# Four-layer graph network on one core: one word per group for the conditional stores, eight count buffers, and a split that reads four blocks a step

## The chip, the core and the metric

The kernel runs on one core of one Trainium2 chip. The metric is the device time of one launch in microseconds (us), the median of repeated runs, lower is better. The profile is one execution recorded by the hardware profiler.

## What is computed

The reference puts four graph layers over one graph of N = 3125 nodes with D = 128 features and E = 103125 edges (`src`, `dst`, given sorted by `dst`, each edge of one of 64 types). Each layer is followed by `x = layernorm(x + layer(x))`:

```python
x = _layernorm(x + _L0_gnn_ref(x, edge_index, ...))   # attention, 4 heads
x = _layernorm(x + _L1_gnn_ref(x, edge_index, ...))   # mean over neighbours, two linear maps
x = _layernorm(x + _L2_gnn_ref(x, edge_index, ...))   # 3 rounds of x + sum over neighbours, two linear maps
x = _layernorm(x + _L3_gnn_ref(x, ..., edge_type_64))  # 3 hops with attention over typed edges
```

Only two things of it matter here. The first three layers need, for each pair of nodes, how many edges run between them: a table of counts of 3125 x 3125. And that table is made by the kernel itself, from the list of edges, ahead of the layers.

## The kernel before, in words

The work goes in stages, each a block that all five engines enter and leave together. The stages ahead of the layers are these three.

`sort_edges` sorts the edges into NB = 100 buckets. A bucket is one of W = 25 windows of 128 head nodes and one of Q = 4 quarters of QC = 782 tail nodes. GpSimd (POOL in the profile) scatters the edges into their sorted places with 806 indirect DMAs, and VectorE (DVE) makes small tables beside that. Two of them, `k.bucket_of` and `k.ends_bucket`, say of each of NG = 368 groups of edges which bucket it belongs to and whether it is that bucket's last group (lines 528 to 533).

`count_pairs` goes through the 368 groups. A group holds JC = 3 chunks of 128 edges. For each group VectorE writes one 0/1 matrix of heads (line 685) and three of tails (line 688), two buffers deep; TensorE (PE) multiplies them in six matmuls, three for each half of 391 columns (line 729), and adds them in PSUM to one running sum over all groups, which is never cleared; ScalarE (ACT) copies the two halves of the running sum into one of four buffers `cum` (line 745); and GpSimd stores that buffer to `d.cum[1 + bucket]` if the group is the last of its bucket (line 647). For this GpSimd reads two registers from SBUF in each step (lines 643 and 644), waits until both halves are copied (`copied`, the wait of line 645 with the `sem_inc` of line 646), works out the address, and issues a DMA with a condition. Where the condition is 0, the DMA instruction runs and moves nothing. ScalarE writes a buffer again when its DMA of four steps ago has counted up `cum_out[b]`. `ring` (lines 83 to 100) unrolls such a loop by its number of buffers; its branch is line 97. A block 0 of zeros is stored ahead of the first bucket (lines 640 and 625). After its 368 steps VectorE makes rows for a later layer (lines 691 to 701), which SyncE (SP) stores.

`split_counts` takes the running sums apart, 25 steps of one window each, three buffers deep. SyncE loads five neighbouring blocks of `d.cum`, the last one of the window before and the four of this window (line 775); VectorE subtracts them shifted by one block, in one instruction of 3128 columns (line 805), and sums the rows to the degree (line 807); TensorE transposes the result in 25 pieces, ScalarE copies the pieces from PSUM (line 832), and GpSimd stores both the counts (line 784) and the transposed counts (line 787). The loads have one DMA queue (SP's) and the stores another (POOL's), and both queues feed the same 16 DMA engines. A load into a buffer waits for the subtraction of three steps ago.

What sets the order around the change is code alone: each engine runs its list of instructions in order, and semaphores hold an instruction until another engine has counted up.

Of the kernel before, what the change touches and what calls it, by code (L numbers as in the profile page):

```python
# [4 lines left out]
F32 = mybir.dt.float32  # L5
# [42 lines left out]
NR = 4  # L48
NG = (-(-(E + W * (P - 1)) // P) + (Q - 1) * W + (JC - 1) * NB) // JC
NG = -(-NG // NR) * NR  # L50
# [176 lines left out]
def sort_edges(nc, p, d, k):  # L227

    with ExitStack() as ctx:  # L229
# [43 lines left out]
        end_row = m.sb("end_row", [P, NI])  # L273
        block_at = m.sb("block_at", [P, NBK])
# [111 lines left out]
        def _(dve):  # L386
# [184 lines left out]
def count_pairs(nc, d, k):  # L571

    with ExitStack() as ctx:
# [14 lines left out]
        zero = m.sb("zero", [P, QC])  # L588
# [17 lines left out]
        cleared = m.sem("cleared")  # L606
        copied = m.sem("copied")
        cum_out = [m.sem(f"cum_out{b}", pool_dma=True) for b in range(4)]
# [7 lines left out]
        def _(sp):  # L616
# [7 lines left out]
            sp.wait_ge(cleared, 1)  # L624
            sp.dma_start(d.cum[0, :, :], zero[:, :]).then_inc(tables_out, 16)
# [9 lines left out]
            sp.wait_ge(tables_out, 16 * (6 + 2 * HR if rest else 5 + HR))  # L635

        @block.gpsimd
        def _(pool):
            nc.gpsimd.iota(tail_i[:, :], [[1, QC]], base=0, channel_multiplier=0).then_inc(iota_written, 1)  # L639
            nc.gpsimd.memset(zero[:, :], 0.0).then_inc(cleared, 1)  # L640
# [8 lines left out]
            for b in range(4):  # L649
                pool.wait_ge(cum_out[b], 16 * (NG // 4))  # L650

# [83 lines left out]
        def _(act):  # L735
# [10 lines left out]
            ring(act, NG, 4, step)  # L746


def split_counts(nc, d, k):
# [3 lines left out]
    with ExitStack() as ctx:  # L753
        m = Core(nc, ctx, "split")
        cum = [m.sb(f"cum{b}", [P, QC + NC]) for b in range(B)]
# [4 lines left out]
        padding_set = m.sem("padding_set")  # L760
        cnt_ready = m.sem("cnt_ready")
# [33 lines left out]
        def _(dve):  # L795
            for b in range(B):
                nc.vector.memset(cnt[b][:, NC:NP], 0.0).then_inc(padding_set, 1)

            def step(t, b, kk):
                dve.wait_ge(cum_in[b], (kk + 1) * 16)  # L800
                if used(kk):
# [3 lines left out]
                nc.vector.tensor_tensor(cnt[b][:, 0:NC], cum[b][:, QC:QC + NC], cum[b][:, 0:NC], ALU.subtract).then_inc(cnt_ready, 1)  # L805
# [5 lines left out]
        def _(pe):  # L811
            pe.wait_ge(padding_set, B)
# [12 lines left out]
        def _(act):  # L825
            def step(t, b, kk):
                if used(kk):
# [1145 lines left out]
def build(nc, p, out, debug=None):  # L1973
    Core.ended = []
    with ExitStack() as ctx:
# [21 lines left out]
        d.cum = nc.dram_tensor("cum", (NB + 1, P, QC), F32).ap()  # L1997
# [11 lines left out]
        with ExitStack() as inner:  # L2009
# [4 lines left out]
            k.bucket_of = mm.sb("bucket_of", [P, NG], I32)  # L2014
# [100 lines left out]
```

## Time and profile before

| what | us |
|---|---|
| median of 3 runs (7817.44 to 7824.94) | 7820.05 |
| the profiled execution's own time | 7820.99 |
| span of its trace, first to last instruction | 7819.3 |
| of it: from the start to GpSimd's first step of the count loop | 1204 |
| the 368 steps of the count loop | 768 |
| the split | 326.0 |
| all that follows | 5513.4 |

A row of the profile's groups reads: line, engine, operation, what is written and from what, how many times; then the time that they took together, the mean of one, and the time that the engine stood idle just before them with what the profile takes to have ended it. Register instructions of an engine's sequencer (loads of a register, arithmetic on registers, branches) are no busy time of the engine; they are listed by line with the letter q behind the engine. So an engine that looks idle may have a sequencer at work.

### The profile page before, as it was taken

The page shows a single profiled execution, that of the slowest core. Times are in us where ns is not written, and L with a number is a line of the kernel's source. Part 1 is how long each engine was busy: PE and PEld are TensorE (multiplying, and loading weights), DVE is VectorE, ACT ScalarE, POOL GpSimd, SP SyncE. Part 2 cuts the span into 40 slices and gives each one's busy share as a digit, 9 for nine tenths or more (in the row PEclk, how much of TensorE's full clock was granted, in tenths as well). Part 3 has the DMA queues.
Part 4 walks back from the last instruction along what each step waited for, and adds up shares of the span by engine and source line. Part 5 has one row for each costly group of instructions (what it writes and reads, how often), then busy time and mean ns, then how long its engine had stood idle before and what let it go on. Part 6 is the DMA issues. An engine that isn't in the chain of part 4 may idle for free. (4 is left out here: it accounts for less than half of the span.)

```text
span 7819.3 us, 121927 instructions
## 1 busy us (share of the span) xinstructions
PE 5229.6 (67%) x27793; PEld 3303.7 (42%) x27793; DVE 4169.0 (53%) x9590; ACT 2850.5 (36%) x5543; POOL 3346.2 (43%) x3810
## 2 busy tenths in 40 slices
PE   8200006666332068787688699998799997899995
PEld 4100002222331033333344566666566665666664
DVE  9200006777547999891200555555555554555555
ACT  0000004444223268680000354444444444444443
POOL 2777770000110000000000577776677774777773
PEclk9555558889666589998899899999899998999998
DMA  0000001111983212126576465666665666565665
GB/s 17 2 2 2 2 2 60 59 58 41 361 329 124 103 63 68 52 66 221 187 258 224 119 133 132 132 133 106 136 132 132 132 132 103 134 133 132 132 133 87
DMA packets 714234, 893.91 MB, mean 114 GB/s; under 512 B 127578, under 2 KB 611664, under 8 KB 694800
## 3 DMA queue, kind: packets, MB, share of 16 engines
q1 hardware_dynamic: 578976, 599.10, 28.5%
q0 software_dynamic: 129968, 291.21, 14.5%
q10 hardware_dynamic: 5184, 2.38, 0.1%
q8 instruction: 43, 0.70, 0.0%
q14 instruction: 63, 0.52, 0.0%
HBM read 658.44 MB, written 341.12 MB: 128 GB/s over the span
## 5 line engine op out<-in xcount | busy, mean ns | idle before, releaser
L1721 POOL DMA_INDIRECT hop_tail_rows<-nodes,hop_tail_at x2568 | 2436.2, 949 | 2992.2 <-DVE hop_tail_at L1865 2214.4
L1906 DVE TENSOR_TENSOR hop_rt<-hop_tail_rows,hop_ps_rel 128x512 f32<-128x512 f32 x642 | 441.5, 688 | 1014.0 <-DMA hop_tail_rows<-nodes,hop_tail_at 987.9
L339 POOL DMA_INDIRECT slots<-sort_rec,sort_pos_i x806 | 777.7, 965 | 376.9 <-issue 245.3
L1811 ACT COPY hop_rtT<-hop_ps_rtT 128x512 f32<-128x512 f32 x642 | 376.3, 586 | 1364.2 <-PE hop_ps_rtT L1740 1357.2
L1770 PEld LDWEIGHTS hop_ps_sum<-hop_rt,hop_exT 128*128 128x128 f32 x5136 | 676.6, 192 | 317.1 <-issue 301.2
L1783 PE MATMUL hop_ps_logit<-hop_right,hop_left 128*128 128x256 f32 x2568 | 726.0, 405 | 0.0
L1763 PE MATMUL hop_ps_right<-hop_rtT,graph_kw 128*128 128x512 f32 x1284 | 712.7, 637 | 1.4 <-ACT hop_rtT L1811 1.4
L1770 PE MATMUL hop_ps_sum<-hop_rt,hop_exT 128*128 128x129 f32 x5136 | 683.0, 275 | 6.1 <-ACT hop_exT L1816 6.1
L1251 PE MATMUL asum_ps<-asum_e_all,asum_lhs 128*99 128x416 f32 (+3 forms) x1600 | 574.9, 502 | 153.5 <-DVE asum_e_all L1214 153.5
L729 PE MATMUL count_acc<-count_tail_hot,count_head_hot 128*128 128x391 bf16 x2208 | 496.4, 372 | 265.8 <-ACT count_cum L745 220.7
L1823 ACT ACTIVATE hop_ex<-hop_ps_logit,hop_neg_max 128x256 f32<-128x256 f32 x1284 | 539.8, 472 | 313.8 <-DVE hop_neg_max L1895 304.9
L708 PE MATMUL count_acc<-all_zerosb 128*128 128x391 bf16 x2 | 0.8, 510 | 899.8 <-PEq L229 899.8
L1344 PE MATMUL agg_ps<-agg_cnt,agg_rows 128*128 128x512 f32 (+1 forms) x1400 | 546.8, 554 | 47.1 <-DMA agg_cnt<-cnt 39.3
L1740 PE MATMUL hop_ps_rtT<-all_ident,hop_rt 128*128 128x128 f32 x2568 | 419.4, 286 | 206.4 <-DVE hop_rt L1906 197.2
L1783 PEld LDWEIGHTS hop_ps_logit<-hop_right,hop_left 128*128 128x128 f32 x2568 | 434.9, 189 | 179.0 <-issue 145.7
L745 ACT COPY count_cum<-count_acc 128x391 f32<-128x391 f32 x736 | 344.6, 487 | 419.9 <-DMA cum<-count_cum 272.7
L1921 DVE SCALAR_TENSOR_TENSOR hop_state<-hop_state,hop_scale,hop_ps_sum 128x129 f32<-128x129 f32 x1284 | 444.3, 346 | 64.1 <-PE hop_ps_sum L1770 30.9
L656 DVE CAST count_tail<-count_tail_i 128x782 f16<-128x782 int32 x1 | 1.1, 1081 | 889.9 <-POOL count_tail_i L639 889.9
L1887 DVE TENSOR_REDUCE hop_tile_max<-hop_ps_logit 128x2 f32<-128x512 f32 x642 | 439.9, 685 | 45.4 <-PE hop_ps_logit L1783 31.9
L1740 PEld LDWEIGHTS hop_ps_rtT<-all_ident,hop_rt 128*128 128x128 f32 x2568 | 281.9, 142 | 426.9 <-DVE hop_rt L1906 362.4
L1251 PEld LDWEIGHTS asum_ps<-asum_e_all,asum_lhs 128*99 128x99 f32 (+1 forms) x1600 | 229.1, 153 | 498.2 <-DVE asum_e_all L1214 234.9
L729 PEld LDWEIGHTS count_acc<-count_tail_hot,count_head_hot 128*128 128x128 bf16 x2208 | 199.8, 105 | 562.4 <-ACT count_cum L745 443.9
(424 smaller groups left out, 8934.8 us busy)
## 6 DMA issues: line engine op xcount, KB each, us to landing
cum<-count_cum POOLq DMA_DIRECT2D x368, 391.0 KB
agg_cnt<-cnt SPq DMA_DIRECT2D x75, 1562.5 KB, 8.4
state<-hop_state SPq DMA_DIRECT2D x642, 129.0 KB, 2.7
hop_kinds<-type_rows SPq DMA_DIRECT2D x642, 128.0 KB
hop_left<-left SPq DMA_DIRECT2D x1284, 64.0 KB
split_cum<-cum SPq DMA_DIRECT2D x25, 1955.0 KB
hop_tail_rows<-nodes,hop_tail_at POOLq DMA_INDIRECT x2568
cntT<-split_cntT POOLq DMA_DIRECT2D x25, 1600.0 KB, 14.6
```

The lines of the kernel that those rows point to most:

```text
L339: pool.indirect_dma_start(d.slots, bass.IndirectOffsetOnAxis(ap=pos_i[:, j:j + 1], axis=0), rec[:, j, :].bitcast(I32), None).then_inc(scat ...
L729: mm = nc.tensor.matmul(acc[:, c, 0:QH], head_hot[b][:, j, :], tail_hot[b][:, j, c * QH:(c + 1) * QH], start=False, stop=False, skip_group ...
L1251: mm = nc.tensor.matmul(ps[0:rows, (0 if h < 3 else 4) + c, 0:QC], lhs[b][:, at:at + rows], e[h][:, c * QC:(c + 1) * QC], start=first and ...
L1344: nc.tensor.matmul(ps[:, c, 0:at.stop - at.start], rows[b][:, :], cnt[b][:, at], start=start, stop=stop, skip_group_check=True).then_inc(s ...
L1721: pool.indirect_dma_start(tail_rows[b][:, j, :], None, table_rows, bass.IndirectOffsetOnAxis(ap=tail_at[b][:, j:j + 1], axis=0)).then_inc( ...
L1740: mm = nc.tensor.transpose(ps_rtT[:, j * P:(j + 1) * P], rt[s.slot(6)][:, j, 0:D], k.ident[:, :])
L1763: nc.tensor.matmul(ps_right[:, :], kw[:, :], rtT[s.slot(2)][:, :], start=True, stop=True).then_inc(right_summed, 1)
L1770: mm = nc.tensor.matmul(ps_sum[s.slot(SUMS)][:, u // 2, (u % 2) * MW:(u % 2 + 1) * MW], exT[s.slot(2)][:, j * P:(j + 1) * P], rt[s.slot(6) ...
L1783: mm = nc.tensor.matmul(ps[:, at], left[s.slot(6)][:, u, :], right[s.slot(2)][:, at], start=False, stop=(u == HS - 1), skip_group_check=True)
L1823: act_ex = nc.scalar.activation(ex[s.slot(2)][:, at], ps_logit[s.slot(2)][:, at], ACT.Exp, bias=neg_max[s.slot(2)][:, u:u + 1])
L1906: nc.vector.tensor_tensor(rt[s.slot(6)][:, :, 0:D], tail_rows[s.slot(6)][:, :, :], ps_rel[:, :].rearrange("p (j f) -> p j f", f=D), ALU.mu ...
L1921: nc.vector.scalar_tensor_tensor(state[b][:, u, :], was, scale[b][:, u:u + 1], ps_sum[s.slot(SUMS)][:, u // 2, (u % 2) * MW:(u % 2 + 1) * MW],
```

## The change

- The two tables become one. `sort_edges` writes the bucket and the end flag into two rows of floats and then one word for each group, bucket + 128 x flag, into `k.group_word` (one more VectorE instruction on 368 columns). GpSimd reads one register in each step and takes the bucket as `word & 127` and the flag as `word >> 7`.
- `cum` has eight buffers, not four, and the loops of ScalarE and GpSimd are unrolled by eight. NG, rounded up to a multiple of eight, stays at 368.
- The store goes to `d.cum[bucket]`, without the block of zeros ahead. The memset of that block and its store go. `d.cum` is declared with 128 blocks.
- The split loads four blocks a step. The block that came from the window before is kept in SBUF instead: ScalarE copies the last block of each window into one of three buffers `edge`, ahead of its copies of that step; a first `edge` of zeros stands for the window before the first. VectorE subtracts in two instructions, of 782 columns (from `edge`) and of 2346 columns, with a wait of its own between them. The load into a buffer waits for `edge_ready` too.

The core of the diff:

```diff
@@ sort_edges
-                c.link(nc.vector.tensor_copy(k.bucket_of[:, r * n:(r + 1) * n], row.rearrange("p (g j) -> p g j", j=JC)[:, :, 0]))
+                c.link(nc.vector.tensor_copy(bucket_row[:, r * n:(r + 1) * n], row.rearrange("p (g j) -> p g j", j=JC)[:, :, 0]))
...
-                c.link(nc.vector.tensor_tensor(k.ends_bucket[:, r * n:(r + 1) * n], row.rearrange("p (g j) -> p g j", j=JC)[:, :, 0],
+                c.link(nc.vector.tensor_tensor(ends_row[:, r * n:(r + 1) * n], row.rearrange("p (g j) -> p g j", j=JC)[:, :, 0],
                                                steps[:, r * n:(r + 1) * n], ALU.is_equal))
+            c.link(nc.vector.scalar_tensor_tensor(k.group_word[:, :], ends_row[:, :], 128.0, bucket_row[:, :], ALU.mult, ALU.add))
@@ count_pairs
-        cum = [m.sb(f"cum{b}", [P, QC]) for b in range(4)]
+        cum = [m.sb(f"cum{b}", [P, QC]) for b in range(CUMS)]
...
-            sp.wait_ge(cleared, 1)
-            sp.dma_start(d.cum[0, :, :], zero[:, :]).then_inc(tables_out, 16)
...
-                to = pool.value_load(k.bucket_of[0:1, bass.ds(t, 1)], min_val=0, max_val=NB - 1)
-                last = pool.value_load(k.ends_bucket[0:1, bass.ds(t, 1)], min_val=0, max_val=1)
+                word = pool.value_load(k.group_word[0:1, bass.ds(t, 1)], min_val=0, max_val=127 + NB)
+                to, last = word & 127, word >> 7
                 pool.wait_ge(copied, (t + 1) * 2)
                 pool.sem_inc(k.issue, 1)
-                pool.dma_start(d.cum[1:NB + 1, :, :][bass.ds(to, 1), :, :].rearrange("s p f -> p (s f)"), cum[b][:, :], cond=last).then_inc(cum_out[b], 16)
-            ring(pool, NG, 4, step)
+                pool.dma_start(d.cum[bass.ds(to, 1), :, :].rearrange("s p f -> p (s f)"), cum[b][:, :], cond=last).then_inc(cum_out[b], 16)
+            ring(pool, NG, CUMS, step)
@@ split_counts
             def load(t, b, kk):
                 if used(kk):
                     sp.wait_ge(cnt_ready, t - B + 1)
+                    sp.wait_ge(edge_ready, t - B + 1)
                 sp.dma_start(cum[b][:, :].rearrange("p (s f) -> p s f", f=QC),
-                             d.cum[bass.ds(t * Q, Q + 1), :, :].rearrange("s p f -> p s f")).then_inc(cum_in[b], 16)
+                             d.cum[bass.ds(t * Q, Q), :, :].rearrange("s p f -> p s f")).then_inc(cum_in[b], 16)
@@ VectorE, step t of the split
                 dve.wait_ge(cum_in[b], (kk + 1) * 16)
+                if used(kk) or b:
+                    dve.wait_ge(edge_ready, t)
...
-                nc.vector.tensor_tensor(cnt[b][:, 0:NC], cum[b][:, QC:QC + NC], cum[b][:, 0:NC], ALU.subtract).then_inc(cnt_ready, 1)
+                nc.vector.tensor_tensor(cnt[b][:, 0:QC], cum[b][:, 0:QC], edge[(b - 1) % B][:, :], ALU.subtract).then_inc(first_ready, 1)
+                dve.wait_ge(first_ready, t + 1)
+                nc.vector.tensor_tensor(cnt[b][:, QC:NC], cum[b][:, QC:NC], cum[b][:, 0:NC - QC], ALU.subtract).then_inc(cnt_ready, 1)
@@ ScalarE, step t of the split
+                act.wait_ge(cum_in[b], (kk + 1) * 16)
+                if used(kk):
+                    act.wait_ge(first_ready, t - B + 2)
+                elif b == B - 1:
+                    act.wait_ge(first_ready, 1)
+                nc.scalar.copy(edge[b][:, :], cum[b][:, NC - QC:NC]).then_inc(edge_ready, 1)
                 if used(kk):
                     act.wait_ge(cntT_out[b], kk * 16)
```

Where ScalarE's list changes order is the split. Its first three steps before are these rows (`split6_cntT` is the transposed result, `split6_ps` the PSUM tile, and the names in brackets are the semaphores waited for):

```order
L824 UNCONDITIONAL_BRANCH [waits barrier_Pool_Activation_PE_DVE_SP_release]
L832 COPY split6_cntT0<-split6_ps 128x512 [waits split6_turned] x6
L832 COPY split6_cntT0<-split6_ps 128x128 [waits split6_turned]
L832 COPY split6_cntT1<-split6_ps 128x512 [waits split6_turned] x6
L832 COPY split6_cntT1<-split6_ps 128x128 [waits split6_turned]
L832 COPY split6_cntT2<-split6_ps 128x512 [waits split6_turned] x6
L832 COPY split6_cntT2<-split6_ps 128x128 [waits split6_turned]
```

Now the copy into `edge` stands at the head of each step, behind all copies of the step before:

```order
L833 UNCONDITIONAL_BRANCH [waits barrier_Pool_Activation_PE_DVE_SP_release]
L841 COPY split6_edge0<-split6_cum0 128x782 [waits split6_cum_in0]
L847 COPY split6_cntT0<-split6_ps 128x512 [waits split6_turned] x6
L847 COPY split6_cntT0<-split6_ps 128x128 [waits split6_turned]
L841 COPY split6_edge1<-split6_cum1 128x782 [waits split6_cum_in1]
L847 COPY split6_cntT1<-split6_ps 128x512 [waits split6_turned] x6
L847 COPY split6_cntT1<-split6_ps 128x128 [waits split6_turned]
L841 COPY split6_edge2<-split6_cum2 128x782 [waits split6_first_ready,split6_cum_in2]
L847 COPY split6_cntT2<-split6_ps 128x512 [waits split6_turned] x6
L847 COPY split6_cntT2<-split6_ps 128x128 [waits split6_turned]
```

So the `edge` of step 1 is made when ScalarE is through with step 0, and VectorE's step 2 waits for it.

## Rows read from the trace of the kernel before

**Rows 1.** Stretches: busy PE, PEld, DVE, ACT, POOL; clock; DMA share, GB/s.
```profile
1204.00:1972.00 768.00, 494.00 (x2200) 198.83 (x2198) 566.71 (x1472) 343.63 (x734) 69.66 (x368) 0.89 0.14 54
1979.90:2305.90 326.00, 121.82 (x625) 115.37 (x625) 170.84 (x53) 89.14 (x175) 53.19 (x50) 0.65 1.00 402
```

**Rows 2.** Waits in the count loop: engine, line, waited for: us, times, longest.
```profile
POOL cum L647 <- ACT count_cum L745: 573.9, 274, 28.8
...
ACT count_cum L745 <- DMA cum<-count_cum: 272.7, 131, 3.7
```

**Rows 3.** Timeline of the count loop: start, length, engine, line, idle before.
```profile
1305.24 0.56 DVE L685 TENSOR_TENSOR count_head_hot<-all_node,count_heads 128x384 bf16<-128x384 bf16 x1 [0.87 <-PE count_acc L729]
...
1305.86 0.99 ACT L745 COPY count_cum<-count_acc 128x391 f32<-128x391 f32 x2 [0.26 <-PE count_acc L729]
...
1306.84 0.54 POOL L647 DMA_DIRECT2D cum<-count_cum  x1 [2.31 <-ACT count_cum L745]
...
1308.27 0.56 DVE L685 TENSOR_TENSOR count_head_hot<-all_node,count_heads 128x384 bf16<-128x384 bf16 x1
1308.61 0.04 POOL L647 DMA_DIRECT2D cum<-count_cum  x1 [1.23 <-issue]
...
1309.70 0.87 ACT L745 COPY count_cum<-count_acc 128x391 f32<-128x391 f32 x2 [2.85 <-DMA cum<-count_cum]
...
1310.47 0.04 POOL L647 DMA_DIRECT2D cum<-count_cum  x1 [1.82 <-ACT count_cum L745]
```

**Rows 4.** Sequencer of POOL by line: count: ns min/median/max.
```profile
L643 POOLq FUSED_REGOPS  x641: 42/158/186, 1174.4 to 1969.5; - x161
...
L644 POOLq TENSOR_LOAD <-prep_ends_bucket x368: 282/290/720, 1174.7 to 1969.8; - x184
L644 POOLq FUSED_REGOPS  x368: 152/153/158, 1175.0 to 1970.1; - x184
...
L644 POOLq ALU_OP  x364: 32/32/49, 1210.6 to 1969.8; - x182
...
L647 POOLq FUSED_REGOPS  x368: 171/171/179, 1203.7 to 1970.5; - x184
...
L647 POOL DMA_DIRECT2D cum<-count_cum x368: 44/44/775, 1204.2 to 1970.9; - x184
```

**Rows 5.** Timeline, POOL alone, across the branch of its loop.
```profile
1402.96 0.04 POOL L647 DMA_DIRECT2D cum<-count_cum  x1 [1.14 <-issue]
1405.20 0.04 POOL L647 DMA_DIRECT2D cum<-count_cum  x1 [2.20 <-ACT count_cum L745]
```

**Rows 6.** POOL's stores in the count loop, all 368 instructions: busy, mean ns.
```profile
L647 POOL DMA_DIRECT2D cum<-count_cum x368 | 69.7, 189 | 726.0 <-ACT count_cum L745 573.9 <-issue 152.1
```

**Rows 7.** DMA queues during the split: packets, MB, share of 16 engines' time.
```profile
q0 software_dynamic: 14000, 81.00, 60.7%
q1 hardware_dynamic: 16400, 50.05, 39.8%
```

**Rows 8.** Split: VectorE's first subtraction, ScalarE's copies, landing of the transposed stores.
```profile
1987.85 3.42 DVE L805 TENSOR_TENSOR split_cnt<-split_cum 128x3128 f32<-128x3128 f32 x1 [7.55 <-DMA split_cum<-cum]
...
L832 ACT COPY split_cntT<-split_ps x175: 271/586/641, 1992.5 to 2295.8; 128x512 f32<-128x512 f32 x150, 128x128 f32<-128x128 f32 x25
...
DMA to landing us min/median/max: 7.3/14.6/24.2
```

**Rows 9.** Timeline at both ends of the count stage.
```profile
1174.68 1.08 DVE L656 CAST count_tail<-count_tail_i 128x782 f16<-128x782 int32 x1 [889.92 <-POOL count_tail_i L639]
...
1965.03 0.26 DVE L701 CAST count_kinds<-count_rec 88x128 bf16<-88x128 f32 x1
...
1970.91 0.04 POOL L647 DMA_DIRECT2D cum<-count_cum  x1 [1.81 <-issue]
```

**Rows 10.** Timeline of VectorE where TensorE held it up.
```profile
1311.56 0.56 DVE L685 TENSOR_TENSOR count_head_hot<-all_node,count_heads 128x384 bf16<-128x384 bf16 x1 [1.72 <-PE count_acc L729]
...
1315.45 0.56 DVE L685 TENSOR_TENSOR count_head_hot<-all_node,count_heads 128x384 bf16<-128x384 bf16 x1
```

More of the change, by code:

```diff
@@ L48 @@
 NR = 4
+CUMS = 8
 NG = (-(-(E + W * (P - 1)) // P) + (Q - 1) * W + (JC - 1) * NB) // JC
-NG = -(-NG // NR) * NR
+NG = -(-NG // CUMS) * CUMS
 NI = NG * JC
@@ L273, in sort_edges @@
         end_row = m.sb("end_row", [P, NI])
+        bucket_row = m.sb("bucket_row", [P, NG])
+        ends_row = m.sb("ends_row", [P, NG])
         block_at = m.sb("block_at", [P, NBK])
@@ L605, in count_pairs @@
         counted = m.sem("counted")
-        cleared = m.sem("cleared")
         copied = m.sem("copied")
-        cum_out = [m.sem(f"cum_out{b}", pool_dma=True) for b in range(4)]
+        cum_out = [m.sem(f"cum_out{b}", pool_dma=True) for b in range(CUMS)]
         block = ctx.enter_context(nc.Block())
@@ L634, in _ @@
                 sp.dma_start(d.type_rows[full * P:NCK, :], kinds[0:rest, full, :]).then_inc(tables_out, 16)
-            sp.wait_ge(tables_out, 16 * (6 + 2 * HR if rest else 5 + HR))
+            sp.wait_ge(tables_out, 16 * (5 + 2 * HR if rest else 4 + HR))
         @block.gpsimd
@@ L639, in _ @@
             nc.gpsimd.iota(tail_i[:, :], [[1, QC]], base=0, channel_multiplier=0).then_inc(iota_written, 1)
-            nc.gpsimd.memset(zero[:, :], 0.0).then_inc(cleared, 1)
             def step(t, b, kk):
-                to = pool.value_load(k.bucket_of[0:1, bass.ds(t, 1)], min_val=0, max_val=NB - 1)
-                last = pool.value_load(k.ends_bucket[0:1, bass.ds(t, 1)], min_val=0, max_val=1)
+                word = pool.value_load(k.group_word[0:1, bass.ds(t, 1)], min_val=0, max_val=127 + NB)
+                to, last = word & 127, word >> 7
                 pool.wait_ge(copied, (t + 1) * 2)
                 pool.sem_inc(k.issue, 1)
-                pool.dma_start(d.cum[1:NB + 1, :, :][bass.ds(to, 1), :, :].rearrange("s p f -> p (s f)"), cum[b][:, :], cond=last).then_inc(cum_out[b], 16)
-            ring(pool, NG, 4, step)
-            for b in range(4):
-                pool.wait_ge(cum_out[b], 16 * (NG // 4))
+                pool.dma_start(d.cum[bass.ds(to, 1), :, :].rearrange("s p f -> p (s f)"), cum[b][:, :], cond=last).then_inc(cum_out[b], 16)
+            ring(pool, NG, CUMS, step)
+            for b in range(CUMS):
+                pool.wait_ge(cum_out[b], 16 * (NG // CUMS))
         @block.vector
@@ L745, in step @@
                     nc.scalar.copy(cum[b][:, c * QH:(c + 1) * QH], acc[:, c, 0:QH]).then_inc(copied, 1)
-            ring(act, NG, 4, step)
+            ring(act, NG, CUMS, step)
 def split_counts(nc, d, k):
@@ L754, in split_counts @@
         m = Core(nc, ctx, "split")
-        cum = [m.sb(f"cum{b}", [P, QC + NC]) for b in range(B)]
+        cum = [m.sb(f"cum{b}", [P, NC]) for b in range(B)]
+        edge = [m.sb(f"edge{b}", [P, QC]) for b in range(B)]
         cnt = [m.sb(f"cnt{b}", [P, NP]) for b in range(B)]
@@ L760, in split_counts @@
         padding_set = m.sem("padding_set")
+        edge_ready = m.sem("edge_ready")
+        first_ready = m.sem("first_ready")
         cnt_ready = m.sem("cnt_ready")
@@ L797, in _ @@
                 nc.vector.memset(cnt[b][:, NC:NP], 0.0).then_inc(padding_set, 1)
+            nc.vector.memset(edge[B - 1][:, :], 0.0).then_inc(padding_set, 1)
+            dve.wait_ge(padding_set, B + 1)
             def step(t, b, kk):
                 dve.wait_ge(cum_in[b], (kk + 1) * 16)
+                if used(kk) or b:
+                    dve.wait_ge(edge_ready, t)
                 if used(kk):
@@ L811, in _ @@
         def _(pe):
-            pe.wait_ge(padding_set, B)
+            pe.wait_ge(padding_set, B + 1)
             def step(t, b, kk):
@@ L1996, in build @@
         d.sub_last = nc.dram_tensor("sub_last", (1, W), I32).ap()
-        d.cum = nc.dram_tensor("cum", (NB + 1, P, QC), F32).ap()
+        d.cum = nc.dram_tensor("cum", (128, P, QC), F32).ap()
         d.cnt = nc.dram_tensor("cnt", (W, P, NC), F32).ap()
@@ L2013, in build @@
             k.sub_last = mm.sb("sub_last", [P, W], I32)
-            k.bucket_of = mm.sb("bucket_of", [P, NG], I32)
-            k.ends_bucket = mm.sb("ends_bucket", [P, NG], I32)
+            k.group_word = mm.sb("group_word", [P, NG], I32)
             k.offset_row = mm.sb("offset_row", [P, NI])
```

1 line of the change is left out of this document (removed).

## The prediction

> **What bounds the kernel now.** I read the stretches first. The change touches two of them, the count loop of 768 us and the split of 326 us [rows 1]; what follows keeps its instructions. In the loop no engine is busy all the time (VectorE 566.71 us of it, TensorE 494.00, ScalarE 343.63), so something that is not counted as busy paces it. The table of waits seems to answer: GpSimd waits 573.9 us for ScalarE's copies, ScalarE 272.7 us for GpSimd's stores [rows 2]. Both can't be the pace. The timeline decides. ScalarE ends its copies at 1306.85 and then stands still until 1309.70, because all four buffers wait for GpSimd. In that standstill GpSimd still takes its time: it issues at 1306.84, at 1308.61 and then at 1310.47, the last one put down to a wait for ScalarE of 1.82 us [rows 3]. But the copies that step needed were done before 1306.85. So GpSimd waits for nothing there, and the 1.86 us from issue to issue is its own sequencer.
>
> The register rows say what it does: two loads from SBUF of 0.290 us, behind each a bundle of range checks (0.158 and 0.153), bundles of 0.042 and 0.171 for addresses, an addition of 0.032, and the store instruction of 0.044 if it moves nothing [rows 4]. That is 1.18 us; the other 0.68 us lies between these and a few smaller instructions, about 0.05 us behind each. Steps that end a turn of the loop take more: 2.24 us from 1402.96 to 1405.20 [rows 5], 0.35 more than one that doesn't, with its usual 1.86 to 1.94. A store that moves data takes up to 0.775 us [rows 4]. **GpSimd's sequencer paces the loop**, at 768/368 = 2.09 us a step.
>
> The next pace below it is VectorE's. Unhindered, two of its steps take 3.03 us (1305.24 to 1308.27 [rows 3]), 1.515 a step, 557 us for 368.
>
> The split is another case. The two queues hold 60.7% and 39.8% of the 16 engines' time [rows 7], over 100% with rounding, at 402 GB/s: the DMA engines are never free. VectorE's 170.84 us and ScalarE's 89.14 us of 326 [rows 1] leave room. **Bytes pace the split.**
>
> **The change part by part.**
>
> *One word in place of two registers.* Out go one load (0.290), one bundle of checks (0.153) and one addition (0.032), with about 0.05 behind each: 0.475 + 0.15 = 0.625 us. In come an AND, one register operation (0.032), and the shift, which the built program bundles with a range check (two operations); one assertion stays as it was. The trace of before has no such bundle on GpSimd. Its cost lies between the 0.042 of a bundle without checks and the 0.158 of one with three operations, two of them checks [rows 4]; I take 0.10, the middle, as it holds one check. With 0.05 behind each that is 0.032 + 0.10 + 0.10 = 0.23 us, so 0.39 a step, and 0.33 to 0.45 by the ends. I take 0.38. Times 368: **-140 us** (-121 to -166).
>
> *Unrolling by eight.* The first four steps ran outside the loop, so there were 91 turns; now there are 45. 46 turns of 0.35 us [rows 5]: **-16 us**.
>
> *Eight buffers.* GpSimd did not wait for copies, so more room ahead of it speeds nothing by itself. It does keep ScalarE ahead now that GpSimd's shortest step (1.86 - 0.38 = 1.48) comes under VectorE's 1.515: 0 us, as long as GpSimd's mean stays above VectorE's. It does: 768 - 156 = 612 us, 1.66 a step, against 557. If it did not, 557 would be the floor.
>
> *Stores beside a busier VectorE.* 368 store instructions took 69.7 us [rows 6]; without the 268 skipped ones at 0.044 the 100 real ones took 0.58 each, up to 0.775 [rows 4]. VectorE was busy 566.71 of 768 us, 74%, and will be 92% of 612. If all 100 took 0.775, that would be +20 us, and 0 is the other end. I take **+5 us**, since most lie near the low end even at 74%. The Trainium skill (SBUF — State Buffer, section "SBUF: two separate sides") says that GpSimd can't write the descriptors of a DMA while VectorE holds the SBUF port that they share, and that the DMA then waits for VectorE's instruction to end. The spread up to 0.775 us may be that; what the rule would cost if it held every store is a rival below.
>
> *The table in the sort.* One more VectorE instruction. VectorE had been idle for 889.92 us when the count stage began [rows 9], behind GpSimd's scatters: 0 us. With that cover gone it would be under 1.1 us, the price of a conversion twice as wide [rows 9].
>
> *The block of zeros.* Its memset and store lie outside the loop, beside the loading of the edges: 0 us. At the loop's other end VectorE's last row was done at 1965.03 and GpSimd's last step at 1970.91 [rows 9]; with eight buffers VectorE is further ahead, so that stays hidden.
>
> *Four blocks for five.* The load queue carries these 25 loads alone, 39.8% of 326 us = 130 us of all engines' time; a fifth of it is 26 us. **-25 us**, with -27 and 0 as ends: 0 if the new waits let the DMA engines run dry.
>
> *The new waits in the split.* ScalarE's copy of 782 columns has no row; a copy of 391 takes about 0.49 (two in 0.99 [rows 3]), so at most 0.99 each, 25 us of ScalarE's free 237. Queued behind it are that step's copies from PSUM, and VectorE's next step waits for it. VectorE's step t needs the `edge` of t-1, which stands behind ScalarE's seven copies of t-2. Those are done some 6 us after their subtraction, and the steps are 13 us apart, so there is a step of slack. The subtraction in two parts adds a wait on VectorE, which is idle half the time: 0 us.
>
> Sum: -140 - 16 + 5 - 25 = -176 us. The profiled execution took 7820.99 us, 0.9 above the median, so about **7645 us**.
>
> **The rivals.**
>
> *The split gains nothing* (10%). The edge chain delays loads just enough to give the bytes back. For it: three engines now turn in one circle where two did. Against it: the step of slack. 7645 + 25 = 7670.
>
> *VectorE and TensorE become the pace* (7%). Where TensorE held VectorE up, two steps took 3.89 us (1311.56 to 1315.45 [rows 10]), 1.95 a step, 716 us, a gain of 52 only: 7820.99 - 52 - 25 = 7744. The granted clock in the loop was 0.89 of 2.4 GHz [rows 1], so TensorE spent time at 1.2 GHz. Against it: these hold-ups follow ScalarE's standstill.
>
> *VectorE holds GpSimd off* (6%). If each of the 100 stores had to wait out VectorE's longest instruction, 0.56 us [rows 3], that is 56 us for my 5: 7696. It is what the rule named above would give at its hardest. The 0.775 as the most seen at 74% speaks against it.
>
> *The register loads are not the pace* (7%). The change then does not do what its word is for. If the copies paced GpSimd, as the table of waits has it, and eight buffers freed nothing, the split alone remains: 7796 (4%). If ScalarE's 272.7 us for stores [rows 2] was the whole tie, the loop falls to VectorE's 557 us: 7820.99 - 211 - 25 = 7585 (3%).
>
> *Lockstep in the split, slower* (3%). ScalarE's `edge` stands behind its copies, these behind the landing of the transposed store of three steps ago, and the next load now waits for `edge` too. If that closed so that one window at a time passes, a step is 8 us to load (1979.90 to 1987.85), 3.4 to subtract, 6 for TensorE and ScalarE, 14.6 for the store to land [rows 8]: 32 us, 25 of them 800, 474 more than now, 7820.99 - 151 + 474 = 8144 us in all. It turns the sign from 19 us a step on (326 + 151 = 477 us). The landing of 14.6, at most 24.2, spread over three buffers, speaks against it.
>
> **How the numbers follow.** The forecast has 67%. Its own ends: -166 - 16 + 0 - 27 = -209 gives 7612, and -121 - 16 + 20 + 0 = -117 gives 7704. I take 7605 to 7710, which holds the first rival, the third, and small misses; the other cases left out are about 17%. A measurement can tell about 0.2%, 16 us, from no change. All cases but lockstep are faster by more than that, 97%; of lockstep's 3% I give 1% to an end that just eats the gain.
>
> **What would show it.** In the profile after: one load of about 0.29 us per step on GpSimd, 368 in all; the loop at about 612 us with ScalarE still waiting for GpSimd's stores, in long standstills, as GpSimd stays the pace; a split near 300 us with the DMA share still at 1.00 and the load queue at 40 MB. If VectorE's matrices come without a gap, the pace was mis-sized; if the DMA share of the split falls below 1, the new waits cost.

## The result, and the profile after

The changed kernel takes 7634.31 us, median of 4 runs (7632.07 to 7640.86); the kernel before took 7818.74 us (7815.78 to 7824.94) beside it. The ratio is 0.9764, with a 95% interval of 0.9748 to 0.9781: faster by 184.4 us. The forecast was 7645. The profiled execution of the changed kernel took 7640.86 us (the slowest of its four), 180.1 less than the profiled one before.

The two stretches of [rows 1], in the changed kernel (columns as there):

```profile
1204.00:1811.50 607.50, 430.53 (x2201) 178.50 (x2199) 563.50 (x1473) 348.26 (x734) 68.86 (x368) 0.99 0.18 68
1819.60:2121.70 302.10, 122.21 (x625) 115.84 (x625) 175.42 (x79) 101.14 (x200) 53.18 (x50) 0.66 1.00 401
```

The count stretch went from 768.0 to 607.5 us with the same 368 stores and as many VectorE instructions (1472 before, 1473 now). VectorE was busy 74% of it and is now busy 93%. The split went from 326.0 to 302.1 us, with the DMA share still at 1.00. These two make 160.5 + 23.9 = 184.4 us; the rest of this execution, mostly what follows the split, took some 4 us longer, so 180.1 us are left.

The instructions of the lines that read the word (L642) and issue the store (L646), by line, over the whole kernel (count: ns min/median/max, first to last start in us):

```profile
L642 POOLq TENSOR_LOAD <-prep_group_word x368: 287/294/705, 1174.4 to 1809.1; - x184
...
L646 POOLq ALU_OP  x368: 32/32/45, 1204.2 to 1810.0; - x184
...
L646 POOL DMA_DIRECT2D cum<-count_cum x368: 44/44/765, 1204.7 to 1810.4; - x184
```

There is one load a step where there were two, and the loads take what they took in [rows 4]; the AND is the 0.032 us of the forecast. From the first to the last store of the loop is 605.7 us; before it was 766.7 (1204.2 to 1970.9 [rows 4]).

The bundle of shift and check alone, in a window that holds just that one:

```profile
L646 POOLq FUSED_REGOPS  x1: 92/92/92, 1502.3 to 1502.3; - x1
```

It takes 0.092 us; the forecast had 0.10, between 0.042 and 0.158.

GpSimd's stores in a piece of the loop (start, length, idle before), to be held against [rows 3]:

```profile
1499.79 0.54 POOL L646 DMA_DIRECT2D cum<-count_cum  x1 [1.83 <-ACT count_cum L744]
1501.18 0.04 POOL L646 DMA_DIRECT2D cum<-count_cum  x1 [0.84 <-ACT count_cum L744]
1502.92 0.04 POOL L646 DMA_DIRECT2D cum<-count_cum  x1 [1.70 <-issue]
1504.38 0.04 POOL L646 DMA_DIRECT2D cum<-count_cum  x1 [1.41 <-ACT count_cum L744]
```

The plain step, from a skipped store to a skipped store, is 1.46 us here (1502.92 to 1504.38), 0.40 less than the 1.86 of [rows 3]. But the step before it took 1.74, and nothing in the list of its instructions was added. The register load in it was slow; a window on that step shows it:

```profile
L642 POOLq TENSOR_LOAD <-prep_group_word x1: 582/582/582, 1501.3 to 1501.3; - x1
```

It took 0.582 us where the median is 0.294. It began 1.5 us behind the start of the real store at 1499.79. This is not in the forecast, and the experiments come back to it.

Who waits in the loop (us, times, longest), as in [rows 2]:

```profile
POOL cum L646 <- ACT count_cum L744: 414.1, 274, 29.5
...
ACT count_cum L744 <- DMA cum<-count_cum: 103.6, 70, 2.0
...
DVE count_head_hot L684 <- PE count_acc L728: 38.1, 80, 1.0
```

The 414.1 us is again GpSimd's own register work put down to ScalarE. The trace shows that directly. Where GpSimd does wait for copies, a gap opens ahead of its semaphore instruction (line 646 before, 645 now), which otherwise begins about 0.045 us behind the register instruction ahead of it. Over the 368 steps such gaps make 0.4 us before and 1.2 us now, all at the start of the loop. ScalarE still waits for stores, so GpSimd is still the pace, but ScalarE waits 103.6 us in place of 272.7, and never longer than 2.0 us. The long standstills of [rows 3] are gone.

The split by line (busy us, mean ns, idle before and its releaser), then its DMA queues and landings, to be held against [rows 7, 8]:

```profile
L847 ACT COPY split_cntT<-split_ps 128x512 f32<-128x512 f32 (+1 forms) x175 | 82.5, 567 | 172.5 <-DMA cntT<-split_cntT 133.9 <-PE split_ps L829 38.3
...
L812 DVE TENSOR_TENSOR split_cnt<-split_cum,split_edge 128x782 f32<-128x782 f32 x25 | 24.3, 973 | 99.5 <-DMA cnt<-split_cnt 93.3 <-DMA split_cum<-cum 5.5 <-PE split_ps L829 0.7
L841 ACT COPY split_edge<-split_cum 128x782 f32<-128x782 f32 x25 | 22.5, 899 | 25.6 <-DMA split_cum<-cum 25.6
```

```profile
q0 software_dynamic: 14000, 81.00, 65.7%
q1 hardware_dynamic: 13200, 40.04, 34.6%
...
cntT<-split_cntT POOLq DMA_DIRECT2D x25, 1600.0 KB, 31.8
```

In the kernel before, VectorE's subtraction was this row:

```profile
L805 DVE TENSOR_TENSOR split_cnt<-split_cum 128x3128 f32<-128x3128 f32 x25 | 85.4, 3417 | 140.0 <-DMA split_cum<-cum 140.0
```

The load queue moved 40.04 MB in place of 50.05, and both queues together still fill the engines. Both queues' bytes fell to 0.924 of what they were (131.05 to 121.04 MB), their packets to 0.895 (30400 to 27200) and the time to 0.927: the time went with the bytes, not with the number of packets. The edge copy takes 0.90 us (at most 0.99 was forecast). What changed is who waits: VectorE waited 140.0 us for loads and now waits 5.5 us for them; VectorE and ScalarE now wait for stores to land (93.3 and 133.9 us), and the transposed store lands in 31.8 us where it landed in 14.6. The loads come sooner and the stores carry the queue.

### The profile page after: what moved, and what is told of

The parts are those of the page before. It is cut to its first block and busy times, and to the rows that moved or that the text cites. A ratio compares the mean times of both kernels' runs of the same rounds, so it can differ in the third digit from the quotient of the medians.

```text
span 7639.2 us, 121432 instructions
## 1 busy us (share of the span) xinstructions
PE 5168.5 (68%) x27793; PEld 3295.1 (43%) x27793; DVE 4178.2 (55%) x9617; ACT 2866.3 (38%) x5568; POOL 3343.5 (44%) x3809
## 5 line engine op out<-in xcount | busy, mean ns | idle before, releaser
L728 PE MATMUL count_acc<-count_tail_hot,count_head_hot 128*128 128x391 bf16 x2208 | 432.4, 332 | 169.3 <-ACT count_cum L744 102.3
## 6 DMA issues: line engine op xcount, KB each, us to landing
cntT<-split_cntT POOLq DMA_DIRECT2D x25, 1600.0 KB, 31.8
```

## The experiments

Each kernel below was timed in five rounds against the kernel before. The theory is the forecast's: GpSimd's register work paces the count loop, bytes pace the split. The rivals are that the buffers made the gain, that the stores or other engines pace the loop, and that the edge chain (ScalarE's copy of a window's last block, and the waits of VectorE and of the loads for it) costs.

**1. Everything but the eight buffers and the body of eight.**

```diff
-CUMS = 8
+CUMS = 4
```

> The changed kernel with four buffers and a loop body of four steps in place of eight. Theory (GpSimd's own register work paces the count loop, the buffers carry nothing): only the 46 loop turns come back, at 0.16 to 0.35 us each, so 168 to 177 us below the kernel before (the changed kernel: 184), ScalarE still stands waiting for stores, and the loads slowed behind a store stay about 86. Rival (the eight buffers carry a good part, since ScalarE waited 273 us for stores in the kernel before): 100 us or more of the gain is lost, so at most 85 us below the kernel before.

Measured: 7661.39 us against 7823.32, ratio 0.9794 (0.9781 to 0.9807), 161.9 us below the kernel before. The loop's stores and, from GpSimd's timeline, four steps around a loop turn with no real store near:

```profile
L646 POOL DMA_DIRECT2D cum<-count_cum x368: 44/44/772, 1204.8 to 1833.7; - x184
```

```profile
1768.79 0.04 POOL L646 DMA_DIRECT2D cum<-count_cum  x1 [1.42 <-ACT count_cum L744]
1770.26 0.04 POOL L646 DMA_DIRECT2D cum<-count_cum  x1 [1.42 <-ACT count_cum L744]
1772.07 0.04 POOL L646 DMA_DIRECT2D cum<-count_cum  x1 [1.77 <-ACT count_cum L744]
1773.60 0.04 POOL L646 DMA_DIRECT2D cum<-count_cum  x1 [1.49 <-ACT count_cum L744]
```

The loop takes 628.9 us, 137.8 less than before: the word's part. The rest, 23.2 us of loop, is more than the theory gave to the turns and far from the rival's 100. The step with the turn (the branch back to the head of the loop) takes 1.81 us, 0.34 over the plain 1.47, and the step behind it 1.53, another 0.06. Slow loads, of more than 0.4 us, were 62 in the loop, where the changed kernel has 85.

**2. The eight buffers and the body of eight alone**, in the kernel before.

```diff
-            ring(pool, NG, 4, step)
+            ring(pool, NG, 8, step)
...
-            ring(act, NG, 4, step)
+            ring(act, NG, 8, step)
```

(and `cum`, `cum_out` and the rounding of NG to 8.)

> The kernel before with eight buffers and a loop body of eight steps, nothing else. Theory: 46 loop turns fewer at 0.2 to 0.35 us, so 9 to 16 us below the kernel before; GpSimd's step stays near 2.05 us and ScalarE's wait for stores stays above 200 us in sum. Rival (buffers were the bound): the wait of 273 us goes and the loop falls to VectorE's 557 us, some 200 us below the kernel before.

Measured: 7786.65 us, ratio 0.9954 (0.994 to 0.9967), 36.7 us below. The loop's stores, and steps around a turn:

```profile
L647 POOL DMA_DIRECT2D cum<-count_cum x368: 44/44/755, 1203.8 to 1932.7; - x184
```

```profile
1855.51 0.04 POOL L647 DMA_DIRECT2D cum<-count_cum  x1 [1.81 <-ACT count_cum L745]
1857.61 0.04 POOL L647 DMA_DIRECT2D cum<-count_cum  x1 [2.06 <-ACT count_cum L745]
1859.47 0.04 POOL L647 DMA_DIRECT2D cum<-count_cum  x1 [1.82 <-ACT count_cum L745]
```

The loop takes 728.9 us, 37.8 less. The rival's 200 is out: ScalarE still waited 219.8 us for stores and the plain step is still 1.86. But the theory's 9 to 16 is out too, and the rows say why. In the kernel before, the step behind the turn of [rows 5] ends here:

```profile
1407.14 0.04 POOL L647 DMA_DIRECT2D cum<-count_cum  x1 [1.90 <-ACT count_cum L745]
```

With four steps in the body a turn costs 0.39 us over a plain step (2.24 against 1.85), and the step behind it 0.09 (1.94); with eight in the body the turn's step takes 2.10 and the one behind it 1.86, so 0.25 and nothing. 91 turns of 0.48 against 45 of 0.25 make 43.7 - 11.3 = 32.4 us. Loads above 0.4 us fell from 29 to 12, which gives another 6.5 (9.7 us over the median before, 3.1 now). Together that is 38.9, for 37.8 measured.

**3. The body of eight with four buffers**, to part the two.

```diff
-                if used(kk):
-                    act.wait_ge(cum_out[b], kk * 16)
+                if used(kk) or b >= 4:
+                    act.wait_ge(cum_out[b % 4], (kk * 2 + b // 4) * 16)
```

(and `cum[b % 4]`, `cum_out[b % 4]` in the store and the copy.)

> The changed kernel with the loop body of eight steps kept but only four buffers, each used twice in a body. It parts the two halves of the step that eight buffers brought together. Theory (the shorter chain of loop turns is the whole of it, the buffers carry nothing): the same as the changed kernel within 5 us, loop 601 to 611 us. Rival (the buffers carry what four buffers with a body of four steps lost, 23 us of loop): loop 620 us or more.

Measured: 7637.81 us, ratio 0.9763 (0.9749 to 0.9776), the changed kernel's time within a few us. The loop's stores and the steps around a turn:

```profile
L646 POOL DMA_DIRECT2D cum<-count_cum x368: 44/44/772, 1205.1 to 1808.6; - x184
```

```profile
1748.98 0.04 POOL L646 DMA_DIRECT2D cum<-count_cum  x1 [1.42 <-ACT count_cum L744]
1750.71 0.04 POOL L646 DMA_DIRECT2D cum<-count_cum  x1 [1.69 <-ACT count_cum L744]
1752.17 0.04 POOL L646 DMA_DIRECT2D cum<-count_cum  x1 [1.41 <-ACT count_cum L744]
```

603.5 us of loop with four buffers, 605.7 with eight: the buffers carry nothing. Against experiment 1 only the body's length differs, and it is worth 25.4 us. The turn's step takes 1.73 (0.27 over plain), the one behind it is plain again.

**4. Sixteen buffers and a body of sixteen.**

```diff
-CUMS = 8
+CUMS = 16
```

> The changed kernel with sixteen buffers and a loop body of sixteen steps: 22 loop turns fewer. Theory (a turn costs GpSimd what its rows around the branch show, 0.15 to 0.35 us with eight steps in the body): 3 to 8 us below the changed kernel. Rival (a turn costs the 0.48 us that it costs with four steps in the body, the slower step behind it counted): 10 us or more. Rival (a longer body makes instruction fetching worse): no gain, or slower.

Measured: 7637.78 us, ratio 0.9765 (0.9752 to 0.9778); loop 605.6 us (1204.2 to 1809.8). No gain: the theory's 3 to 8 us did not come. GpSimd's stores around a turn, then around a step further on in the same body:

```profile
1761.12 0.04 POOL L646 DMA_DIRECT2D cum<-count_cum  x1 [1.42 <-ACT count_cum L744]
1762.94 0.04 POOL L646 DMA_DIRECT2D cum<-count_cum  x1 [1.78 <-ACT count_cum L744]
1764.40 0.04 POOL L646 DMA_DIRECT2D cum<-count_cum  x1 [1.41 <-ACT count_cum L744]
1765.94 0.04 POOL L646 DMA_DIRECT2D cum<-count_cum  x1 [1.50 <-ACT count_cum L744]
...
1779.07 0.04 POOL L646 DMA_DIRECT2D cum<-count_cum  x1 [1.42 <-ACT count_cum L744]
1780.60 0.04 POOL L646 DMA_DIRECT2D cum<-count_cum  x1 [1.49 <-ACT count_cum L744]
```

The turn's step is back at 1.82 to 1.83 where no real store is near, 0.37 over plain, so the 23 turns fewer (22 for 45) saved some 4 us. But two steps within the body, the ones that end at 1765.94 and 1780.60, take 0.08 to 0.09 us more than a plain one in each pass of the body, which over its 23 passes costs some 4 us again, and slow loads rose from 85 to 92 (1.8 us). The changed kernel has no such steps; why the long body has them stays open. What a turn costs is not one number, and it can't be carried from one body to another.

**5. The split alone**, in the kernel before.

```diff
-                             d.cum[bass.ds(t * Q, Q + 1), :, :].rearrange("s p f -> p s f")).then_inc(cum_in[b], 16)
+                             d.cum[1:NB + 1, :, :][bass.ds(t * Q, Q), :, :].rearrange("s p f -> p s f")).then_inc(cum_in[b], 16)
```

(and all else that the change does in `split_counts`.)

> The kernel before with only the split changed: four blocks a step and the copied edge. Theory (the split is paced by bytes): the split falls from 326 to about 302 us, 21 to 27 us below the kernel before, with the load queue at 40 MB in place of 50. Rival (the new chain from ScalarE's edge copy to VectorE's subtraction is the pace, or the gain of the profile came from elsewhere): within 8 us of the kernel before, or slower.

Measured: 7797.23 us, ratio 0.9968 (0.9955 to 0.998), 26.1 us below. Its split (columns as in [rows 1]):

```profile
1980.00:2281.90 301.90, 123.08 (x625) 116.44 (x625) 175.28 (x78) 100.58 (x200) 53.18 (x50) 0.65 1.00 401
```

The split is as long as in the changed kernel, with the load queue at 40.04 MB and the count loop left as it was. The theory holds.

**6. No edge chain**, in the changed kernel.

```diff
-                if used(kk) or b:
-                    dve.wait_ge(edge_ready, t)
...
-                nc.vector.tensor_tensor(cnt[b][:, 0:QC], cum[b][:, 0:QC], edge[(b - 1) % B][:, :], ALU.subtract).then_inc(first_ready, 1)
+                nc.vector.tensor_tensor(cnt[b][:, 0:QC], cum[b][:, 0:QC], edge[B - 1][:, :], ALU.subtract).then_inc(first_ready, 1)
...
-                nc.scalar.copy(edge[b][:, :], cum[b][:, NC - QC:NC]).then_inc(edge_ready, 1)
```

> The changed kernel in which the first block of every window is taken against zeros: the copy of the last block on ScalarE and the three waits for it are gone (the subtraction of the window before is left out). Loads and stores move the same bytes. Theory (the DMA engines pace the split, so the chain of copy and subtraction lies beside transfers): within 6 us of the changed kernel, 178 to 190 us below the kernel before, split 296 to 306 us. Rival (the edge chain now holds part of the split: VectorE's wait of 93 us for the store of the counts is its shadow): the split falls by 15 us or more, to 287 us or less.

Measured: 7639.14 us, ratio 0.9765 (0.9751 to 0.9778), 184.2 us below. Its split, from the first load (columns as in [rows 1]):

```profile
1819.00:2120.90 301.90, 121.47 (x625) 114.83 (x625) 175.36 (x79) 81.82 (x175) 53.18 (x50) 0.65 1.00 401
```

ScalarE has 25 copies and 19 us less to do, and the split is as long as in the changed kernel and moves 401 GB/s as there. The edge chain and its three waits cost nothing that shows. VectorE's and ScalarE's waits for stores are still there without the chain (93.9 and 156.9 us), so they come from the DMA engines' queue.

**7. No range check of the word**, in the changed kernel.

```diff
-                word = pool.value_load(k.group_word[0:1, bass.ds(t, 1)], min_val=0, max_val=127 + NB)
+                word = nc.values_load(k.group_word[0:1, bass.ds(t, 1)], engines=(mybir.EngineType.Pool,), min_val=0, max_val=127 + NB,
+                                      skip_runtime_bounds_check_because="...")
```

> The changed kernel with the range check of the loaded word left out (the bundle of 0.169 us, the assertion of 0.018 us and the gaps beside them, 0.25 us a step in all). Theory (GpSimd's register work is still the pace, VectorE is next): GpSimd's skipped step falls from 1.46 to about 1.21 us, its mean from 1.65 to about 1.42, below VectorE's 1.515, so the loop falls from 606 to between 557 and 580 us, 26 to 49 us below the changed kernel (210 to 235 below the kernel before), and GpSimd now waits for ScalarE's copies. The first load after each store now falls 1.2 us behind it, so some 100 loads of 0.5 us or more. Rival (the loop is already held by the stores or by the other engines): within 5 us of the changed kernel.

Measured: 7583.90 us against 7822.14, ratio 0.97 (0.9686 to 0.9713), 238.2 us below the kernel before and so 54 below the changed one. Its loop by stretch (as [rows 1]), by waits (as [rows 2]) and the stores by line (as [rows 4]):

```profile
1203.00:1760.50 557.50, 429.18 (x2201) 184.68 (x2199) 557.28 (x1469) 355.89 (x734) 66.11 (x368) 1.00 0.18 72
```

```profile
ACT count_cum L745 <- PE count_acc L729: 194.4, 367, 0.6
PE count_acc L729 <- DVE count_tail_hot L688: 126.6, 366, 0.4
```

```profile
L647 POOL DMA_DIRECT2D cum<-count_cum x368: 44/44/697, 1203.7 to 1760.0; - x184
```

VectorE is busy 557.28 of 557.50 us, TensorE waits for VectorE at every step and ScalarE for TensorE, and ScalarE's wait for stores has no row left. The loop is at the floor that the forecast gave for VectorE, 557 us. So register work was still the pace of the changed kernel, and it is gone here. GpSimd now does wait for copies: 189 gaps ahead of its semaphore instruction, 39.9 us in all, where the changed kernel had 1.2. The 100 loads that began 1.13 to 1.72 us behind the start of a real store were all slow, between 0.457 and 0.835 us, as expected from where they fall.

**8. One load for two words**, in the changed kernel.

```diff
-                word = pool.value_load(k.group_word[0:1, bass.ds(t, 1)], min_val=0, max_val=127 + NB)
+                if b % 2 == 0:
+                    _, pair = nc.values_load_multi_w_load_instructions(k.group_word[0:1, bass.ds(t, 2)], (mybir.EngineType.Pool,),
+                                                                       min_val=0, max_val=127 + NB)
+                    words[:] = pair
+                word = words[b % 2]
```

(and `words = []` ahead of the step.)

> The changed kernel in which one register load takes the words of two steps. Theory (the loads lie on the path): 184 loads fewer at 0.29 us and 0.07 us of address work, so GpSimd's mean falls from 1.65 to about 1.45 us, below VectorE's 1.515: the loop falls to between 557 and 580 us, 26 to 49 us below the changed kernel; of the loads only those at the start of the step right behind a store's step or the one after can be slow, some 40 to 60 in place of 86. Rival (a load of two words takes twice as long, so the work of a load is per word): a gain of 13 us or less. Rival (register work isn't the pace): within 5 us of the changed kernel.

Measured: 7600.96 us, ratio 0.9719 (0.9706 to 0.9732), 221.2 us below the kernel before and 37 below the changed one; loop 570.9 us. The load's line:

```profile
L645 POOLq TENSOR_LOAD <-prep_group_word x184: 507/513/1084, 1174.2 to 1772.5; - x184
```

The gain is in the theory's range, but the first rival was half right: a load of two words takes 0.513 us, against 0.588 for two loads. The 46 loads that began 0.86 to 1.13 us behind a real store all took longer than that, 0.59 to 1.08 us and mostly about 1.03; some 40 to 60 were expected.

**9. Both**, shown against experiment 8.

```diff
                     _, pair = nc.values_load_multi_w_load_instructions(k.group_word[0:1, bass.ds(t, 2)], (mybir.EngineType.Pool,),
-                                                                       min_val=0, max_val=127 + NB)
+                                                                       min_val=0, max_val=127 + NB,
+                                                                       skip_runtime_bounds_check_because="...")
```

> The changed kernel with both: one load for two words and no range check of them. Theory (VectorE's 1.515 us a step, with the matmuls behind it, is the next pace): no more than 10 us below the better of the two alone, loop 555 to 575 us, GpSimd standing at the wait for ScalarE's copies. Rival (GpSimd still paces, since the stores' 0.54 us and the loads behind them weigh more than thought): the two savings add, the loop at 540 us or less.

Measured: 7584.64 us, ratio 0.9697 (0.9683 to 0.971), no different from experiment 7; loop 557.0 us, VectorE busy 557.45 of 558.50. The savings don't add: VectorE's floor holds.

**10. The odd steps' words and stores on SyncE**, in the changed kernel.

```diff
+            def step(t, b, kk):
+                if b % 2 == 1:
+                    word = sp.value_load(k.group_word[0:1, bass.ds(t, 1)], min_val=0, max_val=127 + NB)
+                    to, last = word & 127, word >> 7
+                    sp.wait_ge(copied, (t + 1) * 2)
+                    sp.dma_start(d.cum[bass.ds(to, 1), :, :].rearrange("s p f -> p (s f)"), cum[b][:, :], cond=last).then_inc(cum_out[b], 16)
+            ring(sp, NG, CUMS, step)
```

(GpSimd's step returns at once for odd `b`; the semaphores of the odd buffers are SyncE's; each engine waits for its own buffers at the end.)

> The changed kernel in which SyncE reads the words of the odd steps and issues their stores, and GpSimd those of the even steps. Theory (the pace is the engine that reads the words): each has 1.5 to 2.2 us of work for two steps of 1.515 us on VectorE, so both wait for ScalarE's copies and the loop falls to VectorE's pace, 555 to 580 us. Rival (the stores themselves or their landing pace the loop): within 5 us of the changed kernel. Rival (two kinds of DMA issue side by side cost more): above the changed kernel.

Measured: 7581.13 us, ratio 0.9695 (0.9681 to 0.9708), 241.0 us below the kernel before and about 57 below the changed one: with experiment 7, which can't be told from it, the fastest. The loop takes 555.8 us (1204.0 to 1759.8 over both engines), VectorE's floor once more, with every range check in place.

It also settles the slow loads. The loads of SyncE and of GpSimd in this kernel by line, then one of SyncE's alone, and the store of GpSimd ahead of it:

```profile
L629 SPq TENSOR_LOAD <-prep_group_word x184: 262/269/794, 1177.4 to 1757.0; - x184
```

```profile
L654 POOLq TENSOR_LOAD <-prep_group_word x184: 287/292/506, 1175.4 to 1755.5; - x184
```

```profile
L629 SPq TENSOR_LOAD <-prep_group_word x1: 754/754/754, 1499.4 to 1499.4; - x1
```

```profile
1498.26 0.54 POOL L658 DMA_DIRECT2D cum<-count_cum  x1 [3.46 <-ACT count_cum L756]
```

SyncE's load at 1499.4 took 0.754 us, 1.14 us behind a store that GpSimd issued. All 46 of SyncE's loads that began 1.0 to 1.75 us behind a real store of GpSimd took over 0.5 us, and 9 that began 0.75 to 1.0 us behind one of its own did too; the rest took about 0.27. GpSimd's loads fell in neither window in this kernel, and none in the loop took over 0.31 us. The packets of a store run from about 1.1 to 2.25 us behind its start on GpSimd, and from 0.84 to 2.03 on SyncE. So a register load that meets the first part of a store's transfer is held up, whichever of the two engines issued the store. In the last part it hardly is: the 40 loads of GpSimd that began 1.77 to 2.03 us behind a store of SyncE took no longer than the others, and of 23 in the changed kernel that began 1.78 to 1.80 us behind a store of GpSimd, 4 took over 0.4 us.

## Why the prediction was right, point by point

The mechanism was right: GpSimd's register work paced the loop before and, at 1.65 us a step, still did after; of its steps' time, real waits for copies made 0.4 us before and 1.2 us after. Experiments 7 to 10 lighten that work in three ways. The loop follows: the one load for two words takes it to 570.9 us, the others to VectorE's floor of 556 to 557, and both savings together no further. So the total came near, but not every term did. The terms of the sum, from the loop's first store to its last, against what the runs showed:

| term | forecast, us | measured, us | from |
|---|---|---|---|
| one word | -140 | -137.8 | 766.7 to 628.9, experiment 1 |
| unrolling by eight | -16 | -25.4 | 628.9 to 603.5, experiment 3 |
| eight buffers | 0 | +2.2 | 603.5 to 605.7 |
| stores beside a busier VectorE | +5 | -0.8, within the above | 69.7 to 68.9 us for all 368 |
| four blocks for five | -25 | -23.9 | split 326.0 to 302.1 |
| all else | 0 | +4.8 | the rest of the two spans |
| sum | -176 | -180.1 | profiled executions |

**One word** came out near by two errors that cancel, which is luck. The plain step lost 0.39 us, not 0.38 (1.853 to 1.460, medians where no real store is near), some 145 us in 368 steps; but slow loads took some of it back, 15.7 us over the median in experiment 1 against 9.7 before. The forecast had no such term. In the changed kernel they cost 23.1 us: 85 loads of over 0.4 us. 77 of them began 1.30 to 1.53 us behind a real store, and every load that began there was slow; four more began at 1.8 us, and the last four fell beside SyncE's stores at the end of the stage. Before, no load began there. 25 began 1.03 to 1.05 us behind a store and were slow, and the next step's began from 1.9 us on and, but for one of 56, were not. The shorter step moved that next load forward into the transfer.

**Unrolling** is the term that was mis-sized. The step "46 turns of 0.35 us" took one price for all turns, and it took the price against a usual step of "1.86 to 1.94", where 1.94 is itself the slower step behind a turn. The runs show that with four steps in the body a turn cost 0.48 us in the kernel before and 0.40 in experiment 1, the slower step behind it counted, and with eight only 0.25 to 0.27. So each turn that went was worth more, and the 45 that remained became cheaper too. That the sum came within 4 us is in part luck again: this gain was put 9 us too low and the stores' price 5 us too high, and the other four rows gave 10 us back.

**Stores beside a busier VectorE** were priced 5 us too high, and the rival at 7696 is out. In experiment 7 VectorE is never idle, and the 368 stores took 66.1 us, 0.54 for each of the 100 real ones. The Trainium skill (SBUF — State Buffer, section "SBUF: two separate sides") states that GpSimd can't write descriptors while VectorE holds the port they share; here the longest store fell from 0.775 us at 74% VectorE to 0.697 at 100%, and the first packet came 1.11 us behind the store's start in both, so nothing of such a hold shows with this loop's VectorE instructions.

**The split** came as forecast, by bytes, and experiment 6 shows that the edge chain lies beside transfers. The rivals of no gain and of lockstep are out. So are the other two on the loop: VectorE waited only 38.1 us for TensorE, so TensorE did not become the pace (7744), and experiments 1 to 3 show that the register work carried the loop's gain and the buffers none of it (7796, 7585). That the transposed store's landing doubled, beyond the 24.2 us that was the most before, was not foreseen; it did no harm, as the split fell by its bytes all the same.

**What would show it** held but for one sign. The long standstills of ScalarE were named as the sign that GpSimd is still the pace; it was, at 1.65 us a step against VectorE's 1.515, yet ScalarE never stood over 2.0 us. With the two paces that close, the wait is spread into short pieces (70 waits, 103.6 us).

The +4.8 us in all else lies mostly behind the split. That part took 5513.4 us before and 5517.5 in this execution; in the ten experiments it was between 5508.3 and 5519.2 with no change to it, so no cause is sought.

## What to carry to other kernels

When two engines each seem to wait for the other, look at how long one takes while it needs nothing: the one whose step keeps its length is the pace, and its register loads, range checks and loop turns are then worth counting at full price. Measure a loop turn with the step behind it, and in the body length that will be used. Once such a chain is shortened, the next pace is near: here 54 to 57 us more were to be had, and then VectorE's 1.515 us a step ended it, in each of the three kernels that got so far.

## What the runs showed of the hardware

- A register load of a word from SBUF took 0.29 us on GpSimd and 0.27 on SyncE, but 0.4 to 0.8 us if it met the first part of the transfer of a 391 KB store, also one that another engine issued: 0.74 us when begun 1.13 us behind a store of GpSimd, about 0.65 at 1.25 and 0.56 at 1.5. What the load waits for inside the chip no run here shows.
- Two words in one load took 0.513 us, 0.588 for two loads of one: on GpSimd the price goes mostly by words.
- A loop turn on GpSimd cost 0.34 to 0.39 us with four steps in the body, 0.25 to 0.27 with eight and 0.37 with sixteen, where two more steps of the body took 0.08 to 0.09 us more each. Why stays open.
- A skipped conditional store took 0.044 us on GpSimd and 0.08 to 0.09 on SyncE, one that moves data 0.54 and 0.34. In the changed kernel the two steps around such a store of GpSimd took 0.34 us more than two plain ones (1.87 and 1.38 against twice 1.46), any slow load behind it not counted.
- TensorE's mean granted clock in the loop rose from 0.89 to 0.99 of 2.4 GHz as the standstills went, and TensorE's busy time fell from 494.0 to 430.5 us for as many matmuls.
